# Windowed attention on eight cores: the scores' mask added by VectorE, their maximum subtracted by GpSimd

### What is the reference?

```python
mask = (it < jb) | (it > jb + w) | (jb == -1)
sim = jnp.einsum('bhwie,bhwje->bhwij', bq, bk2) * QK_SCALE
sim = jnp.where(mask, -jnp.finfo(sim.dtype).max, sim)
attn = jax.nn.softmax(sim, -1)
out = jnp.einsum('bhwij,bhwje->bhwie', attn, bv2)
...
for i in range(DEPTH):
    x = attn_layer(shift_tokens(x), Wqkv[i], q_scale[i], k_scale[i], Wo[i]) + x
    x = ffn_layer(shift_tokens(x), ln_g[i], ln_b[i], W1[i], b1[i], W2[i], b2[i]) + x
```

### What was edited?

TensorE no longer writes the mask: the scores' matmuls start their accumulation themselves. VectorE's first pass over the scores is an addition of the mask that reads `bS` and writes `e`; the maximum is then taken from `e`, and GpSimd subtracts it in `e` in place. `bS` is free for the next unit's scores once the mask has been added. The order of the blocks in the steps of the four engines, the age of the units on which some of them run, and the written-out tail are new. The diff, cut to its core (the tails of the engines are left out but for ScalarE's last lines):

```diff
--- before.py
+++ after.py
                                                 rden[:, u.half, :].unsqueeze(2).broadcast_to([P, UH, 2 * WIN]),
                                                 ALU.mult).then_inc(p_ready, 1)
 
+                    def subtract(u):
+                        after(pool, max_done, u.g)
+                        nc.gpsimd.tensor_tensor(e[:, u.half, :, :], e[:, u.half, :, :],
+                                                sm[:, u.half, :].unsqueeze(2).broadcast_to([P, UH, 2 * WIN]),
+                                                ALU.subtract).then_inc(sub_done, 1)
+
                     def own_normal(t):
                         after(pool, d_rd, t)
                         nc.gpsimd.tensor_tensor(p1[:, t % 2, :, :], p1[:, t % 2, :, :],
                                                 rd1[:, t % 2, :].unsqueeze(2).broadcast_to([P, NH, NM]), ALU.mult).then_inc(d_n, 1)
 
                     def step(at):
-                        run(k_normal, at(2))
-                        run(low_and_tables, at(0))
-                        run(x_low, first_half(at(0)))
-                        run(q_sine, at(1))
-                        run(p_normal, at(3))
-                        run(q_normal, at(1))
-                        run(k_sine, at(1))
+                        run(k_normal, at(1))
+                        run(subtract, at(2))
+                        run(low_and_tables, at(-1))
+                        run(x_low, first_half(at(-1)))
+                        run(q_sine, at(0))
+                        run(k_sine, at(0))
+                        run(p_normal, at(2))
+                        run(q_normal, at(0))
                     pipeline(step, -1, N_UNITS)
 
-                    k_normal(unit(60)); q_sine(unit(61)); p_normal(unit(59)); k_sine(unit(61)); q_normal(unit(61))
-                    k_normal(unit(61)); p_normal(unit(60)); own_normal(0); own_normal(1); p_normal(unit(61)); own_normal(2)
-                    own_normal(3); own_normal(4)
+                    k_normal(unit(61)); subtract(unit(60)); p_normal(unit(60)); own_normal(0); subtract(unit(61))
...
                     def step(at):
-                        run(k_halo, at(1))
-                        run(exp_set, tile(at(8)))
+                        run(k_halo, at(0))
                         run(q_square, at(0))
                         run(k_square, at(0))
+                        run(exp_set, tile(at(8)))
+                        run(xn_copy, tile(at(7)))
+                        run(q_copy, at(1))
+                        run(x_high, first_half(at(-1)))
+                        run(p_copy, at(3))
                         run(exponent, at(2))
-                        run(x_high, first_half(at(-1)))
-                        run(q_copy, at(1))
-                        run(xn_copy, tile(at(7)))
-                        run(p_copy, at(3))
+                        run(k_copy, at(1))
+                        run(v_copy, at(0))
+                        run(qk_root, at(0))
+                        run(ffn_root, tile(at(6)))
+                        run(gelu_set, tile(at(7)))
                         run(o_copy, at(4))
-                        run(k_copy, at(1))
-                        run(qk_root, at(0))
-                        run(gelu_set, tile(at(7)))
-                        run(v_copy, at(0))
-                        run(ffn_root, tile(at(6)))
                         run(gelu, tile(at(7)))
                         run(w_high_part, at(-1))
...
-                    ffn_root(unit(61)); gelu_set(unit(59)); gelu(unit(59)); exp_set(unit(59)); xn_copy(unit(61))
-                    own_p_copy(4); gelu_set(unit(61)); gelu(unit(61)); exp_set(unit(61))
+                    gelu_set(unit(59)); gelu(unit(59)); xn_copy(unit(61)); own_p_copy(4); gelu(unit(61))
...
+                    def mask_add(u):
+                        after(dve, s_mm, u.g)
+                        after(dve, pT_mm, u.g - 2)
+                        nc.vector.tensor_tensor(e[:, u.half, :, :].rearrange("p h c -> p (h c)"), bS[:, :],
+                                                mask[:, 0 if u.t == HALO_TILES else 1, :], ALU.add).then_inc(mask_done, 1)
+
                     def maximum(u):
-                        after(dve, s_mm, u.g)
+                        after(dve, mask_done, u.g)
                         after(dve, sub_done, u.g - 2)
-                        nc.vector.tensor_reduce(sm[:, u.half, :], s_view, AX.X, ALU.max).then_inc(max_done, 1)
+                        nc.vector.tensor_reduce(sm[:, u.half, :], e[:, u.half, :, :], AX.X, ALU.max).then_inc(max_done, 1)
...
-                    def subtract(u):
-                        after(dve, max_done, u.g)
-                        after(dve, pT_mm, u.g - 2)
-                        nc.vector.tensor_tensor(e[:, u.half, :, :], s_view, sm[:, u.half, :].unsqueeze(2).broadcast_to([P, UH, 2 * WIN]),
-                                                ALU.subtract).then_inc(sub_done, 1)
...
                     def step(at):
-                        run(subtract, at(2))
-                        run(ffn_add, tile(at(8)))
-                        run(ffn_aggregate, tile(at(6)))
-                        run(q_rotate, at(0))
-                        run(squares, at(0))
+                        run(guard, at(0))
+                        run(k_rotate, at(0))
+                        run(ffn_variance, tile(at(6)))
                         run(denominators, at(2))
-                        run(guard, at(0))
-                        run(ffn_variance, tile(at(6)))
+                        run(attention_add, tile(at(5)))
                         run(reciprocals, at(2))
-                        run(k_rotate, at(0))
-                        run(attention_add, tile(at(5)))
                         newton(at(0), tile(at(6)))
+                        run(mask_add, at(1))
+                        run(ffn_moments, tile(at(5)))
+                        run(ffn_normal, tile(at(6)))
                         run(maximum, at(1))
-                        run(ffn_normal, tile(at(6)))
+                        run(ffn_aggregate, tile(at(5)))
                         run(hidden, tile(at(7)))
-                        run(ffn_moments, tile(at(5)))
+                        run(q_rotate, at(-1))
+                        run(ffn_add, tile(at(7)))
+                        run(squares, at(-1))
...
-                    def mask_in(u):
-                        after(pe, sub_done, u.g - 1)
-                        nc.tensor.matmul(bS[:, :], identb[:, :], mask[:, 0 if u.t == HALO_TILES else 1, :], start=True, stop=True)
-
                     def scores(u):
                         after(pe, qb_ready, u.g)
                         after(pe, kb_ready, u.g)
+                        after(pe, mask_done, u.g - 1)
                         for c in range(UP):
                             for w in range(WINS):
                                 i = ((c // 2 * 2 + w // 2) * 2 + c % 2) * 2 * WIN
@@ -1578,7 +1579,7 @@
                                     at_row = (w % 2 * 2 + a) * WIN
                                     last = nc.tensor.matmul(
                                         bS[at_row:at_row + WIN, i:i + 2 * WIN], qb[rows(a), c, w * WIN:(w + 1) * WIN],
-                                        kb[rows(a), u.half, c, w * WIN:w * WIN + 2 * WIN], start=False, stop=True, skip_group_check=True)
+                                        kb[rows(a), u.half, c, w * WIN:w * WIN + 2 * WIN], start=True, stop=True)
                         last.then_inc(s_mm, 1)
...
                     def own_turn(t):
                         after(pe, kb_ready, N_UNITS - 1)
-                        after(pe, sub_done, N_UNITS - 1)
+                        after(pe, mask_done, N_UNITS - 1)
...
                     def step(at):
-                        run(gate, tile(at(8)))
-                        run(mask_in, at(2))
-                        run(v_project, at(1))
-                        run(scores, at(2))
-                        run(value, tile(at(8)))
                         run(x_turn, tile(at(6)))
                         run(q_project, at(0))
+                        run(value, tile(at(8)))
                         run(k_project, at(0))
+                        run(p_turn, at(3))
                         run(ffn_out, tile(at(8)))
-                        run(p_turn, at(3))
                         run(xn_turn, tile(at(7)))
                         run(q_turn, at(1))
                         run(weighted, at(4))
+                        run(k_turn, at(1))
+                        run(v_project, at(0))
                         run(project_out, at(5))
-                        run(k_turn, at(1))
+                        run(scores, at(1))
+                        run(gate, tile(at(7)))
```

(67 more changed lines are left out.)

### Where does the old version spend its time?

The page is one execution under the profiler, slowest core; times in us unless marked ns, Lnnn a source line. Parts: engine busy times, 40 slices in busy tenths (PEclk is TensorE's granted clock), DMA queues, the critical chain, the costliest instruction groups (busy, mean ns, idle before and its releaser), DMA issues.

```text
span 673.8 us, 27001 instructions; the slowest of 8 cores (669.9 to 673.8 us)
## 1 busy us (share of the span) xinstructions
PE 627.5 (93%) x10297; PEld 523.9 (78%) x10297; DVE 586.0 (87%) x1486; ACT 549.2 (82%) x1170; POOL 465.9 (69%) x467
## 2 busy tenths in 40 slices
PE   3799998779999999999999999999999999999897
PEld 1467697467888888888888888888888888888686
DVE  5757275899999999999999999999999999999984
ACT  2614543677989999999999999999999999999766
POOL 2494001799977888888888888888888877777421
PEclk9969999999999999999999999999999999999999
DMA  7540001242343322443225332253322422222200
GB/s 184 72 133 2 3 4 41 75 110 65 110 113 96 96 66 64 110 145 96 65 65 144 111 95 65 65 152 103 96 65 66 127 65 65 66 65 69 60 6 16
DMA packets 42351, 54.20 MB, mean 80 GB/s; under 512 B 13044, under 2 KB 19954, under 8 KB 42226
## 3 DMA queue, kind: packets, MB, share of 16 engines
q1 hardware_dynamic: 42226, 52.50, 29.1%
HBM read 19.64 MB, written 0.33 MB: 30 GB/s over the span
## 4 chain that ended last, share of the span: by engine, by line
PE 55%; ACT 13%; issue 7%; DVE 2%; POOL 1%; ACTq 0%; DVEq 0%; POOLq 0%
PE psum L1670 7%; PE psum L1657 7%; PE psum L1579 6%; PE psum L1547 5%; PE psum L1538 5%; PE psum L1540 4%; PE psum L1539 4%; PE psum L1640 3%; PE psum L1554 3%; PE psum L1629 3%; ACT pT L1223 2%; PE psum L1617 2%; ACT L1161 2%; ACT ge L1153 2%; PE psum L1710 1%
## 5 line engine op out<-in xcount | busy, mean ns | idle before, releaser
L1076 POOL TENSOR_TENSOR qkn<-rc,r 128x512 f32<-128x512 f32 x62 | 64.7, 1044 | 45.2 <-DVE r L1461 45.2
L1538 PE MATMUL psum<-wqkv_hi,xs_hi 128*128 128x512 f32 x186 | 90.7, 488 | 2.8 <-POOL xs_lo L1118 1.4
L1110 POOL TENSOR_TENSOR rc<-rc,rs 128x512 f32<-128x512 f32 x62 | 79.3, 1280 | 11.2 <-DVE rs L1337 11.2
L1337 DVE TENSOR_TENSOR rc<-psum,tab 128x512 f32<-128x512 f32 x124 | 83.1, 670 | 3.7 <-ACT sq L1186 2.8
L1337 DVE TENSOR_TENSOR rs<-psum,tab 128x512 f32<-128x512 f32 x124 | 84.3, 680 | 0.0
L1579 PEld LDWEIGHTS psum<-kb,qb 64*32 64x32 f32 x3968 | 58.4, 107 | 27.5 <-issue 27.5
L1082 POOL TENSOR_TENSOR rc<-rc,rs 128x512 f32<-128x512 f32 x62 | 79.5, 1283 | 0.1
L1124 POOL TENSOR_TENSOR e<-e,rden 128x512 f32<-128x512 f32 x62 | 64.7, 1044 | 21.5 <-DVE rden L1428 21.5
L1407 DVE TENSOR_REDUCE ss<-sq 128x16 f32<-128x1024 f32 x62 | 75.0, 1209 | 0.0
L1540 PE MATMUL psum<-wqkv_hi,xs_lo 128*128 128x512 f32 x186 | 74.2, 399 | 0.0
L1539 PE MATMUL psum<-wqkv_lo,xs_hi 128*128 128x512 f32 x186 | 73.4, 395 | 0.0
(11 more groups left out here) (213 smaller groups left out, 1697.7 us busy)
## 6 DMA issues: line engine op xcount, KB each, us to landing
v<-vtok SPq DMA_DIRECT2D x186, 128.0 KB, 2.4
stage<-in_L_ffn_Wqkv SPq DMA_DIRECT2D x36, 256.0 KB, 3.9
v<-vtok SPq DMA_DIRECT2D x124, 64.0 KB, 2.0
wo_sb<-in_L_ffn_Wo SPq DMA_DIRECT2D x6, 512.0 KB, 6.2
w_sb<-in_L_ffn_W SPq DMA_DIRECT2D x6, 341.0 KB, 5.0
xtok<-in_hidden SPq DMA_DIRECT2D x1, 768.0 KB, 7.7
consts<-in_constants SPq DMA_DIRECT2D x1, 768.0 KB, 12.9
w_sb<-in_L_ffn_W SPq DMA_DIRECT2D x6, 128.0 KB
```

Source lines behind the costliest of these rows:

```text
L1110: nc.gpsimd.tensor_tensor(whole, whole, rs[:, u.half, 0, :, :, :].rearrange("p h f d -> p (h f d)"), ALU.add)\
L1337: last = nc.vector.tensor_tensor(out, by_head, tab[:, u.layer % 2, i, u.t:u.t + 1, :].rearrange("p t (f d) -> p t f d", f=2) .broadcast_to ...
L1538: nc.tensor.matmul(out_bank, xs_hi[:, u.slot, :], wqkv_hi[:, lb, c], start=True, stop=False)
```

### What were the times without the change?

| what | value |
|---|---|
| time, median of 3 runs | 676.83 us (676.69 to 677.97) |
| profiled execution: its time, and the span of its slowest core | 675.62 us, 673.8 us |
| spans of the 8 cores | 669.9 to 673.8 us |
| TensorE (PE) busy | 627.5 us, 93% of the span |
| VectorE (DVE) busy | 586.0 us, 87% |
| ScalarE (ACT) busy | 549.2 us, 82% |
| GpSimd (POOL) busy | 465.9 us, 69% |

### Faster or slower?

Run time went up by 8.9%.

The changed kernel took 736.91 us (median of 4 runs, 736.0 to 737.51) against 676.76 us before (4 runs): a ratio of 1.0886, 95% interval 1.0866 to 1.0906. It is 60 us slower, and slower on every core alike (spans 731.9 to 735.5 us).

What follows compares the result with a forecast made beforehand. TensorE was taken to set the pace (8.19 of 8.33 us a unit), with GpSimd near level after the change. Savings of 2.6 us in the steps, 2 in the last layer and 1 in the tail made 5.6: 671.2 us, 661 to 683.

Steps and rivals of the forecast that it cites:

- VectorE stays level: VectorE in the steps: gains a pass over the scores, gives one of 0.675 us away, so its load does not change.
- TensorE's saving of 0.22 us a unit: Mask's matmul removed from the chain of waits: 0.22 us a unit, 13.6 us over 62 units if nothing else held.
- The scores' bank comes free: Scores' bank in the steps: claimed free two VectorE passes earlier, helping TensorE's waits; no separate size given.
- GpSimd's extra pass of 1.044 us: GpSimd in the steps: one more pass, priced like its product with the reciprocals, bringing it to 8.01 us a unit.
- The 8.15 to 8.2 us a unit: GpSimd's estimated load in the five layers that prepare the next one, with weight pieces and tables included.
- the 5.6 us of gain: Whole kernel: total saving expected from steps, last layer and tail together, mostly from the steps.
- 0.05 us a unit: Steps of the layers that prepare the next: 8.28 us a unit expected, 0.05 us saved over 52 units.
- The strongest way to the other side: GpSimd becomes the pace, waiting on a three-engine round trip: 0.15 us a unit idle, about 681 us; slower overall had 0.31.
- the 2.6 us counted in the steps: Saving expected over 52 units of the steps, outside the last layer's ten units.
- The tail's saved table loads: ScalarE in the tail drops a table switch and back, one 0.9 us load in the chain; counted as 1 us.

### Why was the prediction wrong?

The forecast was 671.2 us (661 to 683) and faster; measured were 736.9 us against 676.8, slower by 8.9%.

The main cause: the new order of the blocks puts four small VectorE operations, the guard of the squares' sums and three Newton operations on 16 numbers a partition, at moments when GpSimd is in the middle of an operation, and each then stands until GpSimd's ends. They went from 65.8 to 139.4 us of VectorE's time, which made VectorE the pace (196.5 of 200 us busy) and a unit of layers two to five 9.34 us long instead of 8.32. Shown three ways. With these four, and three of the feed-forward norm, as reductions with one SBUF input, in the same order and with the same GpSimd work, the changed kernel took 674.7 us. The kernel before with the same reductions took 670.2 us, so that about 55.6 of the 60.2 us go with the blocking. With the new order alone, mask and subtraction where they were, the kernel took 736.3 us, so it is the order and not the moved work.

How the order does it: before the change the sum of the exponentials (0.67 us) stood between the squares' sums and the guard, and the rotation of k (2 x 0.68 us) between the reciprocals, which release GpSimd's product of 1.04 us, and the Newton operations. The product was then over, or well on its way, when they came. Around one unit of the kernel before (the reciprocals, GpSimd's product, the first two Newton operations):

```profile
412.31 0.19 DVE L1428 RECIPROCAL rden<-den 128x8 f32<-128x8 f32 x1
...
413.56 1.04 POOL L1124 TENSOR_TENSOR e<-e,rden 128x512 f32<-128x512 f32 x1
...
414.19 0.45 DVE L1444 TENSOR_TENSOR r<-r 128x16 f32<-128x16 f32 x1
414.67 0.17 DVE L1451 SCALAR_TENSOR_TENSOR r<-r,ss 128x16 f32<-128x16 f32 x1
```

In the new order the guard stands right behind the squares' sums, and began inside a GpSimd operation in 61 of its 62 executions (35 before). The reciprocals stand right ahead of the Newton operations. The first of these began inside GpSimd's addition for k in 60 of 62 (never before), the second inside the product in 59 of 62 (8 before). With only the reciprocals put behind the Newton operations the kernel took 715.7 us. Apart from that one line the orders of the four engines were changed only together, and how much each has in the rest was not taken apart.

Point by point:

- "VectorE stays level: it gains a pass over the scores and gives one of 0.675 us away." This is the step that failed. By passes it was right: 42.8 + 42.0 us of maximum and subtraction before, 42.6 + 41.7 of mask and maximum after. But VectorE's time depends on what GpSimd does beside it. The trace of before showed it, from 350 to 550 us: the guard's longest execution was 542 ns at a median of 200, the second Newton operation's 966 ns at a median of 174, and over the whole run the first Newton operation took 317 ns on average. I priced the operations that the change touched and took those it only reordered as fixed.
- TensorE's saving of 0.22 us a unit by the mask's matmul that is gone: in the changed kernel it bought nothing, since TensorE was no longer the pace (177.9 of 200 us busy). It was too large by itself too. With the small operations as reductions TensorE was busy 197.7 of 200 us without the change and 196.8 with it; a unit of layers two to five cost it 8.16 and 8.13 us, and took 8.27 us in both. The scores' bank comes free one VectorE pass over it earlier, not two; with the matmul and the late bank put back into the new order the time was the same (736.3 us).
- GpSimd's extra pass of 1.044 us was right in size: its busy time is 62.6 us more. The 8.15 to 8.2 us a unit were somewhat high: 8.02 in layers two to five, 7.92 with the small operations as reductions. That it would set the pace was wrong here: it was busy 173.4 of 200 us and waited for VectorE. With the blocking removed it was busy 190.9 of 200 us, and even then the changed kernel was 4.5 us slower than the kernel before in the same form. So the 5.6 us of gain were too hopeful by themselves: the steps of layers two to five gained nothing, where 0.05 us a unit were counted, and the first layer lost 5.4 us, for which the forecast had no term.
- The strongest way to the other side, a round trip over three engines that GpSimd waits for, 681 us: not what happened. (Its own price, 0.15 us over 52 units, is 7.8 us, and from 671.2 us that gives 679.0; 681 comes out only without the 2.6 us counted in the steps.) With the moved work in the old order the kernel took 784.6 us, and the longest wait was that of ScalarE for the subtraction, 34.5 of 200 us. The new order leaves no such wait, and pays for it with the blocking.
- The tail's saved table loads, 1 us: ScalarE has three instructions less (1167 for 1170), all of them table loads (60 for 63); what they saved was not measured by itself.

### What carries over to other kernels?

Either turn such operations into reductions with one SBUF input, where the arithmetic allows it (here the Newton refinement was left out for it), or keep them away from what releases GpSimd; moving one line of the order was worth 21 us here, and the reductions took 6.6 us off even the kernel before.

### What did the runs show of the hardware?

- A VectorE operation on 16 float32 numbers a partition with two SBUF inputs, or a float32 comparison with a constant from SBUF to SBUF, took 0.12 to 0.18 us when no GpSimd operation was running as it began, and up to 1.30 us beside one. In the changed kernel 156 of 248 executions took over 0.25 us, in the kernel before 60 of 248, and each of these ended 0.03 to 0.04 us after a GpSimd operation.
- The reductions of the same output size took 0.12 to 0.19 us in the changed kernel, though 239 of 248 began beside a running GpSimd operation. The reciprocal of 8 numbers a partition (float32, one SBUF input) took 0.20 to 0.21 us in the 59 of 62 executions that lay wholly inside a GpSimd operation.
- With one number a partition (float32, SBUF to SBUF): an addition of a constant began beside a running GpSimd operation in only 2 of 31 executions of the changed kernel, and took 136 and 144 ns with 0.51 us of that operation left. The product of such a number with itself went from 183 to 292 ns on average; that is five executions of 0.5 to 1.6 us, while the other 26 took 145 to 149 ns. In the timelines around three of the short ones it begins within 0.01 us of GpSimd's product.
- GpSimd hardly waited in turn: its product took 1.063 us on average in the changed kernel for 1.044.
